# Layer-1 FFN rows in the attention's block, its weight unpacked during layer 0

## What was changed

The packed weight, its scales and its mask are rearranged on the way in, so that the weight unpacks already turned. The packed weight is loaded in the preparation of layer 0's FFN weights. The gather stage loads scales and mask in 32 transfers of 16 partitions each, unpacks the weight on VectorE between the rows, in free columns of H, and stores it to DRAM. In layer 1 the weight is loaded as four further slices behind the last head's, and split like them by ScalarE and GpSimd during steps 1 to 4 of the last head. The FFN's work on the rows moves into the attention's block: rows 0 and 1 are turned and multiplied within the last three steps, row 2 behind the last step, the others behind the last output product. The mean and deviation are taken row by row. All 64 steps are written out, without the loop. The FFN's own block is gone (its removal, ScalarE's copies and the new slices' addressing are left out here).

```diff
...
+        v8 = sb("v8", [P, 2, D], mybir.dt.uint8)
+        s16 = H[:, KC + 2, D:2 * D].bitcast(mybir.dt.float16).rearrange("p (h n) -> p h n", h=2)
+        q1, sc1 = H[:, 0:KC, D:2 * D].bitcast(I32), H[:, KC:KC + 2, D:2 * D]
+        names = ("max_part max_turned max_whole scale_link xh_ready xt_psum xt_hi xt_lo xg_psum xg_copied xb_ready "
+                 "scales_loaded unpack_link unpacked")
         S = {n: sem("g_" + n) for n in names.split()}
...
         with nc.Block() as block:
+            @block.sync
+            def _(sp):
+                for i in range(NB1):
+                    p = slice(i * 16 % P, i * 16 % P + 16)
+                    sp.dma_start(s16[p, i * 16 // P], t["scale"][i].partition_broadcast(16)).then_inc(S["scales_loaded"], 16)
+                    sp.dma_start(v8[p, i * 16 // P], t["var_mask"][i].partition_broadcast(16)).then_inc(S["scales_loaded"], 16)
+                for k in range(KC):
+                    sp.wait_ge(S["unpacked"], k + 1)
+                    sp.dma_start(w_ffn1[k], H[:, k, D:2 * D]).then_inc(w_ffn1_stored, 16)
+                sp.wait_ge(w_ffn1_stored, 16 * KC)
+
...
+                link = Chain(dve, S["unpack_link"])
+
+                def unpack(k):
+
+                    dve.scalar_tensor_tensor(H[:, k, D:2 * D], q1[:, k], -8.0, sc1[:, k // 2], ALU.add, ALU.mult)\
+                       .then_inc(S["unpacked"], 1)
+
                 normalize(0, 0)
                 normalize(1, 1)
+                link(dve.tensor_scalar(q1[:, 0::2], packed[:], 15, None, ALU.bitwise_and))
                 lo(0, 0)
-                rows_loop(body, last=3)(dve)
+                for b in range(B):
+                    u = b % 2
+                    if b + 1 < B:
+                        lo(b + 1, 1 - u)
+                    if b + 2 < B:
+                        normalize(b + 2, u)
+                    if b == 0:
+                        link(dve.tensor_scalar(q1[:, 1::2], packed[:], 4, 15, ALU.logical_shift_right, ALU.bitwise_and))
+                        dve.wait_ge(S["scales_loaded"], 16 * 2 * NB1)
+                        link(dve.tensor_scalar(sc1, v8[:], 0.5, 0.5, ALU.mult, ALU.add))
+                    if b == 1:
+                        link(dve.tensor_tensor(sc1, sc1, s16, ALU.mult))
+                    if 2 <= b < 2 + KC:
+                        unpack(b - 2)
+                    row_maxima(b, u)
...
         def steps(eng, body):
-            for n in range(2):
+            for g in range(G1):
                 for b in range(B):
-                    body(n, n, b, n * B + b, False)
-            with eng.Fori(0, G1 // 2 - 2) as i:
-                for n in range(2):
-                    for b in range(B):
-                        body(i * 2 + (n + 2), n, b, i * (2 * B) + ((n + 2) * B + b), False)
-            for n in range(2):
-                for b in range(B):
-                    body(G1 - 2 + n, n, b, (G1 - 2 + n) * B + b, n == 1)
+                    body(g, g % 2, b, g * B + b, g == G1 - 1)
...
+        xh1 = lambda r: stage[:, r % 2, 0:D]
+        add_bias = stage[:, :, D:QK + E1]
+        psXT = lambda r: ps[:, 2 if r >= 3 and r % 2 else 0, :].rearrange("p (k n) -> p k n", k=KC)
+        psF = lambda r: ps[:, 3 if r >= 3 and r % 2 else 1, :]
+        behind = lambda r: r - 1 if r <= 2 else r - 2 if r != 3 else -1
 
...
+                sp.wait_ge(w_ffn1_stored, 16 * KC)
+                load(sp, G1, ffn_slices)
+                for a in range(2):
+                    half = t["L1_ffn_bias"][a * D // 2:(a + 1) * D // 2]
+                    sp.dma_start(add_bias[:, a], half.partition_broadcast(P)).then_inc(S["f_bias_loaded"], 16)
+                for r in range(B):
+                    sp.wait_ge(S["f_out"], r + 1)
+                    sp.dma_start(t["out"][r], X[:, r]).then_inc(S["f_stored"], 16)
+                sp.wait_ge(S["f_stored"], 16 * B)
...
-                    if not last:
-                        for w in plan.get(b, []):
-                            split_lo(pool, g + 1, 1 - n, w)
+                    for w in (ffn_plan if last else plan).get(b, []):
+                        split_lo(pool, g + 1, 1 - n, w)
...
+                def deviation(r):
+                    pool.wait_ge(S["f_eps"], r + 1)
+                    pool.tensor_tensor(rstd[:, r], rstd[:, r], minus_half[:, r], ALU.pow).then_inc(S["f_rstd"], 1)
+
+                def add_bias_to(r):
+
+                    pool.wait_ge(S["f_xh"], r + 1)
+                    x = X[:, r].rearrange("p (a n) -> p a n", a=2)
+                    pool.tensor_tensor(x, x, add_bias, ALU.add).then_inc(S["f_biased"], 1)
+
+                for r in range(4):
...
-                    elif follows(s, 1):
+                    elif s == STEPS - 3:
+                        pe.wait_ge(S["q_two"], STEPS - 1)
+                        ffn_turn(0)
                         turn_k(s + 1)
+                    elif s == STEPS - 2:
+                        pe.wait_ge(S["q_two"], STEPS)
+                        ffn_product(0)
+                        turn_k(s + 1)
+                        ffn_turn(1)
+                    else:
+                        ffn_product(1)
+                        ffn_turn(2)
                     if first_step(s):
...
+                def ffn_turn(r):
+                    pe.wait_ge(S["f_xh"], r + 1)
+                    need(pe, S["f_xt_lo"], behind(r) + 1)
+                    for k in range(KC):
+                        last = pe.transpose(psXT(r)[:, k], xh1(r)[:, k * P:(k + 1) * P], ident[:])
+                    last.then_inc(S["f_xt"], 1)
+
+                def ffn_product(r):
+                    if r == 0:
+                        pe.wait_ge(S["w_lo"], G1 * SLICES + KC)
+                    pe.wait_ge(S["f_xt_hi"], r + 1)
+                    pe.wait_ge(S["f_xt_lo"], r + 1)
+                    need(pe, S["f_out"], behind(r) + 1)
+                    for k in range(KC):
+                        last = mm3(pe, psF(r), XTh[:, r, k], XTl[:, r, k], Wi[0][0][:, k, 0:D], Wi[0][1][:, k, 0:D],
+                                   k == 0, k == KC - 1)
+                    last.then_inc(S["f_y"], 1)
 
...
+                ffn_product(2)
+                ffn_turn(3)
                 pe.wait_ge(S["at_lo"], STEPS + 1)
                 pe.wait_ge(S["x_added"], STEPS + 1)
                 output(1, 1, 1, range(J1)).then_inc(S["y_psum"], 1)
+                for r in range(4, B):
+                    ffn_turn(r)
+                    ffn_product(r - 1)
+                ffn_product(B - 1)
...
-                        for w in plan[b]:
-                            split_hi(act, g + 1, 1 - n, w)
+                    for w in (ffn_plan if last_group else plan).get(b, []):
+                        split_hi(act, g + 1, 1 - n, w)
+                    if s >= STEPS - 3:
+                        ffn_high(s - (STEPS - 3))
                     act.wait_ge(S["at_psum"], s + 1)
                     act.activation(AT[0][:, u], psA.rearrange("p (j n) -> p j n", j=J1), ACT.Copy).then_inc(S["at_hi"], 1)
 
                 steps(act, body)
+                for r in range(3, B):
...
+                def ffn_stats(r):
+                    dve.wait_ge(S["x_added"], (G1 - 1) * B + r + 3)
+                    dve.bn_stats(stats[:, r], X[:, r]).then_inc(S["stat_done"], 1)
+
+                def ffn_moments(r):
+
+                    dve.wait_ge(S["stat_done"], r + 1)
+                    dve.bn_aggr(mv[:, r], stats[:, r]).then_inc(S["f_aggr"], 1)
+                    dve.wait_ge(S["f_aggr"], r + 1)
+                    dve.tensor_scalar(rstd[:, r], mv[:, r, 1:2], EPS, None, ALU.add).then_inc(S["f_eps"], 1)
+
+                def ffn_normalize(r):
+
+                    if r == 0:
+                        dve.wait_ge(S["w_lo"], G1 * SLICES + KC)
+                    need(dve, S["f_xt"], r - 1)
+                    dve.wait_ge(S["f_rstd"], r + 1)
+                    dve.tensor_scalar(xh1(r).rearrange("p (h c q) -> p h c q", h=2, c=2),
+                                      X[:, r].rearrange("p (h q c) -> p h c q", h=2, c=2),
+                                      mv[:, r, 0:1], rstd[:, r], ALU.subtract, ALU.mult).then_inc(S["f_xh"], 1)
+
+                def ffn_low(r):
+                    dve.wait_ge(S["f_xt_hi"], r + 1)
+                    dve.tensor_tensor(XTl[:, r], psXT(r), XTh[:, r].bitcast(F32), ALU.subtract).then_inc(S["f_xt_lo"], 1)
+
+                def ffn_add(r):
+                    dve.wait_ge(S["f_y"], r + 1)
+                    dve.wait_ge(S["f_biased"], r + 1)
+                    dve.tensor_tensor(X[:, r], psF(r), X[:, r], ALU.add).then_inc(S["f_out"], 1)
+
                 def body(g, n, b, s, last_group):
                     u = b % 2
                     ahead = (b + 2) % B
+                    if last_group and b >= 2:
+                        ffn_moments(b - 2)
                     if follows(s, 2):
                         q_first(s + 2, ahead % 2)
...
+                    if s == STEPS - 3:
```

(199 more changed lines are left out.)

## What the kernel has to compute

```python
x = x + _L0_xattn_ref(_layernorm(x), ctx_4096, ctx_4096, ...)
x = x + _L0_ffn_ref(_layernorm(x), ...)        # gathered columns, quantized
x = x + _L1_xattn_ref(_layernorm(x), ctx_4096, ctx_4096, mask, ...)
x = x + _L1_ffn_ref(_layernorm(x), weight_packed, weight_scale, weight_var_mask, bias)

def _L1_ffn_ref(x, weight_packed, weight_scale, weight_var_mask, bias):
    q_lo = packed & 15
    q_hi = packed >> 4 & 15
    q = jnp.stack([q_lo, q_hi], axis=-1).reshape(packed.shape[0], -1)
    scale_eff = scale.astype(jnp.float32) * jnp.where(mask[:, None], 1.0, 0.5)
    w = (q.astype(jnp.float32) - 8.0) * scale_eff      # one scale for a block of 32
    w = w.reshape(out_features, in_features)           # 512 x 512
    return jnp.einsum('bsi,oi->bso', x, w) + bias
```

## The kernel as it stood

| | before |
|---|---|
| median of 3 runs | 1352.23 us |
| profiled execution: time, span | 1350.38 us, 1348.6 us |
| busy over the span: PE, PEld | 1200.0 us (89%), 1044.5 us (77%) |
| busy over the span: DVE, ACT, POOL | 997.6 us (74%), 629.2 us (47%), 311.3 us (23%) |
| granted TensorE clock over the span | 0.949 |

### Profiler output for the unedited kernel

One profiled execution on the slowest core, in us unless ns is written; L12 is line 12 of the kernel. 1 busy time (PEld: TensorE's weight loads), 2 busy tenths in 40 slices (PEclk: granted clock), 3 DMA queues, 4 the chain that ended last, 5 costly groups with the idle time before them and its releaser, 6 DMA issues. The chain is left out here.

```text
span 1348.6 us, 20256 instructions
## 1 busy us (share of the span) xinstructions
PE 1200.0 (89%) x7270; PEld 1044.5 (77%) x7270; DVE 997.6 (74%) x1873; ACT 629.2 (47%) x1130; POOL 311.3 (23%) x273
## 2 busy tenths in 40 slices
PE   6799996778779995787799999999999999999858
PEld 6588885566568883665689999999989999999746
DVE  4676774687468868895688787878878787887654
ACT  4577773455301114232556555555545555555311
POOL 2556563765000000000312111111211111120012
PEclk9799999899879998998899999999999999999879
DMA  5000000432000002000211010111101111100001
GB/s 203 1 1 0 0 0 1 141 122 82 1 0 0 0 0 84 1 0 21 86 27 53 13 44 24 40 40 32 48 16 41 30 34 40 32 25 1 1 25 62
DMA packets 21923, 46.31 MB, mean 34 GB/s; under 512 B 2880, under 2 KB 5056, under 8 KB 21840
## 3 DMA queue, kind: packets, MB, share of 16 engines
q1 hardware_dynamic: 19248, 36.75, 8.6%
q0 software_dynamic: 2592, 8.46, 2.2%
HBM read 40.29 MB, written 4.92 MB: 34 GB/s over the span
## 5 line engine op out<-in xcount | busy, mean ns | idle before, releaser
L548 POOL TENSOR_TENSOR PTl<-PT,PTh 128x512 fp32r<-128x512 f32 x64 | 82.1, 1285 | 62.7 <-ACT PTh L476 62.7
L1893 DVE TENSOR_TENSOR QT1l<-T,QT1h 128x512 fp32r<-128x512 f32 x64 | 91.2, 1425 | 1.2 <-ACT QT1h L1801 1.2
L1865 ACT ACTIVATE ATh<-ps 128x512 fp32r<-128x512 f32 x64 | 38.4, 599 | 107.0 <-PE ps L1739 107.0
L1795 ACT ACTIVATE SW<-ps 64x512 f32<-64x512 f32 x128 | 75.8, 593 | 16.9 <-DVE T L1877 14.1
L1843 ACT ACTIVATE E<-ps 128x512 f32<-128x512 f32 x64 | 38.3, 598 | 96.8 <-PE ps L32 96.8
L1612 POOL TENSOR_TENSOR Wi1l<-stage,Wi1h 128x768 fp32r<-128x768 f32 x16 | 30.2, 1889 | 203.1 <-ACT Wi1h L1607 203.1
L30 PE MATMUL ps<-XTh,Wi0h 128*128 128x256 f32 x256 | 75.7, 296 | 0.0
L30 PE MATMUL ps<-XTh,Wi1h 128*128 128x256 f32 x256 | 75.0, 293 | 0.0
L1801 ACT ACTIVATE QT1h<-T 128x512 fp32r<-128x512 f32 x64 | 40.4, 631 | 72.5 <-DVE T L1888 72.5
L30 PE MATMUL ps<-V1h,Ph 128*128 128x130 f32 x256 | 67.9, 265 | 6.7 <-DVE Pl L1981 5.1
L31 PE MATMUL ps<-XTl,Wi0h 128*128 128x256 f32 x256 | 73.0, 285 | 0.0
(11 more groups left out here) (357 smaller groups left out, 4237.4 us busy)
## 6 DMA issues: line engine op xcount, KB each, us to landing
stage<-in_Wqkv SPq DMA_DIRECT2D x30, 384.0 KB, 3.2
stage<-in_Wo SPq DMA_DIRECT2D x28, 256.0 KB, 3.0
ctx_in<-in_ctx SPq DMA_DIRECT2D x8, 256.0 KB, 5.7
X<-in_x SPq DMA_DIRECT2D x1, 2048.0 KB, 11.1
w_down_quantized<-H SPq DMA_DIRECT2D x8, 256.0 KB, 2.1
wdT<-w_down_quantized SPq DMA_DIRECT2D x2, 1024.0 KB, 6.4
out_x<-X SPq DMA_DIRECT2D x8, 256.0 KB, 2.0
wq_in<-in_L_xattn_Wq SPq DMA_DIRECT2D x1, 1024.0 KB, 13.3
```

The source lines that it names most:

```text
L548: pool.tensor_tensor(by_group(PTs[1], g), by_head(PT[:, g % 2]), by_group(PTs[0], g).bitcast(F32), ALU.subtract).then_inc(pt_lo, 1)
L1795: act.activation(SW[to * HF:(to + 1) * HF], psQ(half)[(1 - to) * HF:(2 - to) * HF], ACT.Copy)\
L1865: act.activation(AT[0][:, u], psA.rearrange("p (j n) -> p j n", j=J1), ACT.Copy).then_inc(S["at_hi"], 1)
L1893: dve.tensor_tensor(QT[1][:, at], T[:], QT[0][:, at].bitcast(F32), ALU.subtract)\
```

## Forecast, written ahead of the run

The prediction took TensorE's products to bound the FFN rows at the end; from 1352 us it took 29 for the end and 2 for clock and loop, and added 4 for the gather: 1325 us, range 1317 to 1336.

## Measured

The edit saved 1.5% of the run time.

The changed kernel takes 1331.61 us (median of 4 runs, 1329.87 to 1334.58) against 1350.87 us before: a ratio of 0.9854, 95% interval 0.9837 to 0.9871, so 19.3 us are gained. The forecast was 1325 us, 1317 to 1336.

A forecast was written before the change was run, and what follows sets the result against it.

The forecast's parts named there:

- The end, forecast 29 us: Behind the attention: ready weight and rows multiplied earlier start the last add near 1316.5 instead of 1345.43, about 29 us saved.
- five rows of 3.14 us: Behind the last output product only FFN rows 3 to 7 remain, bound by TensorE's products: 15.7 us.
- the rows in the steps are nearly free: Rows 0 and 1 inside the last two attention steps count as free, TensorE being busy 31.86 of 42 us.
- The clock in the gaps: Products in the attention's last gaps should keep TensorE's clock up; with the loop's end 2 us saved, an estimate.
- The loop's jump back: The attention loop's back edge goes; together with the kept-up clock 2 us saved, an estimate.
- The gather, forecast 4 us: Layer 0's gather stage grows by 4 us, from unpacking the weight and waiting for 32 small transfers.
- the price put on the 32 loads: Row 0 of layer 0's gather waits for 32 small transfers: 3 us, with nothing in the profile showing it.
- the unpacking 1 to 2: In layer 0's gather, some 7 us of VectorE unpacking work mostly hides in its waits; 1 to 2 us show.
- The forecast's slower case: Gather's 32 transfers land serially at 2.1 us, row 0's maxima some 60 us late: 1381 us; chance of slower 0.05.

## Looking back

### Why the prediction held, and which term was mis-sized

Main cause: the end of the kernel got 27.6 us shorter, because the FFN's weight arrives unpacked and its first rows are multiplied in and right behind the attention's last steps, in TensorE's gaps (with all rows behind the attention the end is 15.9 us longer again); 10.9 us of that were given back in layer 0's gather stage, where VectorE waited for 32 small loads. 1350.87 us became 1331.61.

- **The end, forecast 29 us: right.** From the last attention add to the last FFN add it is 45.19 us before and 13.84 after, 31.35 less. The forecast's five rows of 3.14 us behind the last output product, 15.7 us, are what is left: the last output product ends and row 4's turn begins at 1313.86, and the last add stands at 1329.58. TensorE is the bound there; from 1303.19, within the last step, it is busy for 26.35 of the 26.39 us to the last add. What the forecast left out is that the attention's last steps get longer, which leaves 27.6 of the 31.35 us: row 2's product stands ahead of the last output product (from the last step to the last attention add it is 2.5 us more), and steps 57 to 62 take 1.3 us more. These 1.3 us do not come from the rows: mean and deviation, taken row by row, stand on VectorE between an attention add and the next step's bias add, which are 2.36 us apart where they were 1.92, and steps 57 to 60 are 1.7 us longer together, four times that difference, with and without rows in the later steps. Steps 61 and 62, which hold row 0's product and the start of row 1's, are 0.4 us shorter than before.
- **Both parts of the end were needed.** With the weight ready but all rows multiplied behind the attention, the kernel took 1350.06 us, and its end, from step 57, 112.4 us: before 124.1, after 96.5. So the ready weight is worth 11.7 us, together with the end of the FFN's own block and of its mean and deviation behind the attention, which no run separates from it; the rows within and right behind the steps are worth 15.9. The 1350.06 us still hold the 10.9 us lost in the gather stage. That the rows in the steps are nearly free was right: from step 57 to the last attention add the changed kernel needs 79.6 us, the one with no rows there 78.3. The forecast read TensorE's gaps from 42 us that hold more than the last two steps; from step 61 to the last add TensorE was idle for 9.1 us before, which is still more than two rows of 3.14 us, and for 4.0 us after.
- **The clock in the gaps: right in direction.** From step 61 to the last attention add the granted clock rose from 0.81 to 0.96. TensorE's products behind longer gaps start at half speed: in the kernel with all rows behind the attention, which waits 2.39 and then 1.05 us before the first product, these start 0.43 us apart at a granted clock of 0.55, and later ones 0.24 at 1.00. The Trainium skill (TensorE: Matmul & The Clock Gate, section What's actually happening) gives the array two clocks, 1.2 and 2.4 GHz; these two paces, nearly one to two, agree.
- **The loop's jump back: the 2 us came, and no row stood behind them.** The forecast put 2 us, an estimate without a row, on the clock and the loop's end together. Written out alone, the steps gave 2.1 us (1349.09 against 1351.22), so the jump took all of it, and that the number fits is in part luck. In the changed kernel's trace almost as much is lost in the first steps (1.6 us to step 31), of which writing out accounts for 0.5; the granted clock of step 0 is 0.78 there and 0.91 before, and where the rest comes from was not tested.
- **The gather, forecast 4 us: wrong in size, and the step that failed is the price put on the 32 loads.** The forecast gave them 3 us, with nothing to show it, and the unpacking 1 to 2. The stage grew by 10.9 us. SyncE needs 0.46 us to issue each load, 14.7 us for all, and VectorE stood still for 10.94 us until the last of them had landed, with row 0's maxima behind that wait in its order. The miss of 6.9 us (10.9 against 4) is the size of the 6.6 us by which the kernel is slower than forecast; the time stayed in the range because the range left 11 us above the forecast. With 4 loads of the same bytes the stage took 28.4 us (28.2 before the change) and the kernel 1324.34 us; with the 32 loads kept and first used at row 5 it took 29.1 us and 1322.16 us. So the unpacking itself, about 6 us of VectorE work, hides almost wholly between the rows, and with that wait gone the kernel lands within 3 us of the forecast. The forecast's slower case, loads that land one behind the other at 2.1 us, did not come: they overlap, and only their issues are in series.

The Trainium skill says of starting a transfer that the sequencer's time is "usually small relative to the DMA itself" (DMA: Bandwidth & Descriptors, section Issuing engines are not separate DMA queues). For one load here that holds loosely, 0.42 us of issue beside 1.6 us to landing; for a row of them it does not, since the 32 issues add up to 14.7 us and the landings overlap.

### What to carry to other kernels

Count small transfers by their issues: here one load of 8 or 16 KB cost its queue 0.46 us alike, and one issue that filled all 128 partitions took 0.6 to 0.8 us in place of eight. Where work is slipped into an engine's idle time, look at what stands behind it in that engine's order: the wait for its inputs must end before the idle time does, or the work must move to a later point, which left the stage only 0.8 us longer than before here. A last stage that needs only whole rows can begin in the gaps of the stage ahead, and filled gaps can be worth more than their length: here products behind gaps of 2.39 and 1.05 us started at a granted clock of 0.55, and with the gaps more than half filled the clock from the last step to the attention's last add was 1.00.

### What was not expected of the hardware

VectorE's subtraction of the high part takes 0.69 us in most steps, but 1.80 us in step 62 of the changed kernel, when it starts together with GpSimd's bias add; the timeline of VectorE and then of GpSimd there:

```profile
1291.59 1.80 DVE L2138 TENSOR_TENSOR Pl<-E,Ph 128x512 fp32r<-128x512 f32 x1
```

```profile
1291.56 1.28 POOL L1723 TENSOR_TENSOR X<-X,stage 128x512 f32<-128x512 f32 x1 [0.93 <-DVE stage L2107]
```

With all rows multiplied behind the attention, where GpSimd is idle at that point of the step, it takes 0.69 us. Its two inputs lie in SBUF; the Trainium skill (SBUF — State Buffer, section Who interferes with whom) says that a VectorE instruction with two SBUF inputs contends with a GpSimd instruction that reads SBUF. The trace agrees: the subtraction lasts 1.25 us until GpSimd's end and then 0.55 us, a little under its own 0.69. In step 61, where it starts 0.22 us after GpSimd's bias add, it takes 0.69 us and the add 2.65. In step 62 the longer subtraction stands on the chain that ends last, but it costs little: TensorE has row 0's product and two turns (of a key tile and of row 1) to do meanwhile, and waits 0.27 us for it.
